# The local attention mask: written by ScalarE into PSUM instead of added by mask matmuls

### What does this kernel compute?

```python
# DEPTH = 2, HEADS = 8, DIM_HEAD = 64, WINDOW = 64; x is (8, 512, 128)
bq = q.reshape(b, h, w, WINDOW, d) * QK_SCALE          # a window of 64 queries
bk, bv = (look_around(bk), look_around(bv))            # keys: the window before and its own, 128
sim = jnp.einsum('bhwid,bhwjd->bhwij', bq, bk)
i = bt[:, :, None]
j = btk[:, None, :]                                    # -1 where there is no window before
mask = (i < j) | (i > j + WINDOW) | (j == -1)
sim = jnp.where(mask, -jnp.finfo(sim.dtype).max, sim)
attn = jax.nn.softmax(sim, axis=-1)
out = jnp.einsum('bhwij,bhwjd->bhwid', attn, bv)
```

### What does the change do?

ScalarE writes the mask for a tile (128 x 512, a copy from a constant in SBUF) into each of the two score banks once it has read the transposed probabilities out of them, and the matmuls of the scores accumulate on what stands there. The mask matmuls remain for the first tile of all. The transposes of the probabilities are issued with one start for the bank's four. ScalarE copies `kT` ahead of the first half of `PT`, where it was between the two halves. TensorE waits for the masks of a tile ahead of its scores. A constant `C_FIRST` (the mask of a sequence's first tile, both windows in one) replaces one that the layers didn't use.

```diff
@@ TensorE, transposes of the probabilities
-                                mm = pe.transpose(psS[e][:, p * P:(p + 1) * P], probs[:, e * 4 + p, :], ident)
+                                mm = pe.matmul(psS[e][:, p * P:(p + 1) * P], probs[:, e * 4 + p, :], ident,
+                                               start=(p == 0), stop=(p == 3), is_transpose=True, skip_group_check=True)
@@ TensorE, scores
                         has(pe, pt_done, G, 2 * u)
+                        if n_of(G, u):
+                            has(pe, mask_done, G, 2 * u + 2)
                         for e in range(2):
                             r = slice(e * DH, (e + 1) * DH)
-                            for win in range(2):
+                            for win in range(0 if n_of(G, u) else 2):
                                 pe.matmul(psS[e][win * WIN:(win + 1) * WIN, :], ident_b[r, r],
@@ ScalarE
-                    if b2:
-                        take_scores_T(0)
                     if b1:
                         G, u = b1
                         has(act, tk_full, G, u + 1)
                         act.activation(kT[:, :, WIN + u * P:WIN + (u + 1) * P], psW[:, :].rearrange("p (a b) -> p a b", a=4),
                                        ACT.Copy).then_inc(tk_done[0], 1)
                     if b2:
+                        take_scores_T(0)
                         take_scores_T(1)
+                    if b1:
+                        G, u = b1
+                        if n_of(G, u):
+                            at = C_MASK if u else C_FIRST
+                            for e in range(2):
+                                has(act, pt_done, b2[0], 2 * b2[1] + e + 1)
+                                act.activation(psS[e][:, :].rearrange("p (a b) -> p a b", a=4),
+                                               cst[:, at:at + P].unsqueeze(1).broadcast_to([P, 4, P]),
+                                               ACT.Copy).then_inc(mask_done[0], 1)
+                        else:
+                            act.sem_inc(mask_done[0], 2)
@@ helper: the number of a tile, over layers, sequences and tiles
+        def n_of(G, u):
+
+            return (G[0] * NB + G[1]) * NT + u
@@ constants
+    c[:, C_FIRST:C_FIRST + P] = np.where(ok & ((k >= 64) | (j >= 64)), f(0), f(-1e30))
```

More of the change, by code:

```diff
@@ L53 @@
 BATCHES = MH // HQ
-C_ID, C_CAUSAL, C_MASK, C_MASK0, C_CENTRE, C_NAT, C_OWN, C_HEADS = 0, 128, 320, 448, 576, 704, 832, 1088
+C_ID, C_FIRST, C_MASK, C_MASK0, C_CENTRE, C_NAT, C_OWN, C_HEADS = 0, 128, 320, 448, 576, 704, 832, 1088
 C_SCAN = C_HEADS + 2 * MH
@@ L876, in layers_phase @@
         top_done, less_done = counted("top_done", 8), counted("less_done", 8)
-        probs_done = counted("probs_done", 8)
+        probs_done, mask_done = counted("probs_done", 8), counted("mask_done", 8)
         pt_full, pt_done = counted("pt_full", 8), counted("pt_done", 8)
@@ L894, in layers_phase @@
             "pe": [q_full, k_full, v_full, tq_full, tk_full, sim_full, pt_full, pv_full, ot_full, f_full, out_full],
-            "act": [hT_done, h2n_first_done, sq_done, v_done, tq_done, tk_done, probs_done, pt_done, ot_done,
+            "act": [mask_done, hT_done, h2n_first_done, sq_done, v_done, tq_done, tk_done, probs_done, pt_done, ot_done,
                     h2_done, h2c_done, h2sq_done, gelu_done],
@@ L1564, in constants @@
     c[:, C_ID:C_ID + P] = j == i
-    c[:, C_CAUSAL:C_CAUSAL + 192] = np.where(64 + j % 64 > np.arange(192)[None, :], f(-1e30), f(0))
     q, k = j % 64, i
```

### What did one profiled run look like?

How to read it: one execution, slowest core, us unless ns; L and a number is a source line. 1 busy time by engine, 2 the same in 40 slices (tenths; PEclk the granted TensorE clock), 3 DMA queues, 4 the chain that set the end, 5 groups by cost and what they waited for, 6 DMA issues and landing times.

```text
span 1055.2 us, 28612 instructions
## 1 busy us (share of the span) xinstructions
PE 964.5 (91%) x10976; PEld 706.4 (67%) x10976; DVE 829.0 (79%) x1612; ACT 699.1 (66%) x1219; POOL 635.6 (60%) x504
## 2 busy tenths in 40 slices
PE   5989899999984779999999999999999999999986
PEld 2656666665663567677777777777777777777753
DVE  3587877777764688888888888888889888888852
ACT  4686687577661467776866857767767668577642
POOL 1433532542541688677877877877878778778710
PEclk9999999999997799999999999999999999999997
DMA  3300000000002110101111101101011111111000
GB/s 115 125 5 6 2 6 6 2 6 5 4 4 82 32 26 17 32 16 27 23 27 22 27 17 32 27 17 32 18 26 35 34 23 36 27 32 36 19 11 20
DMA packets 21009, 27.90 MB, mean 26 GB/s; under 512 B 3276, under 2 KB 13068, under 8 KB 20492
## 3 DMA queue, kind: packets, MB, share of 16 engines
q1 hardware_dynamic: 20876, 26.08, 9.8%
HBM read 8.28 MB, written 2.10 MB: 10 GB/s over the span
## 4 chain that ended last, share of the span: by engine, by line
PE 33%; POOL 13%; issue 10%; DVE 8%; ACT 3%; POOLq 0%; DVEq 0%; ACTq 0%
PE f_bank L1015 13%; POOL f_rnorm L1357 5%; PE f_bank L1156 4%; PE f_bank L1177 4%; PE f_bank L1057 4%; POOL f_rot L1361 3%; POOL f_rot L1349 2%; DVE f_hT_part L1399 2%; PE f_bank L1141 2%; DVE f_ssq L1487 2%; PE f_bank L1043 2%; PE f_bank L1133 2%; ACT f_probs L1264 2%; PE f_bank L1169 1%; POOL f_rstd L1335 1%
## 5 line engine op out<-in xcount | busy, mean ns | idle before, releaser
L1349 POOL TENSOR_TENSOR f_rot<-f_rot,f_by_sin 128x512 f32<-128x512 f32 x128 | 168.9, 1324 | 117.0 <-DVE f_by_sin L1480 116.9
L600 POOL TENSOR_SCALAR_AFFINE_SELECT m_AG<-m_AG 128x512 f32<-128x512 f32 x128 | 96.4, 776 | 170.9 <-DVE m_AG L762 170.9
L1357 POOL TENSOR_TENSOR f_rnorm<-f_ssq_c,f_half_neg 128x16 f32<-128x16 f32 x64 | 187.5, 2929 | 5.3
L1015 PE MATMUL f_bank<-f_wqkv_part,f_hT_part 128*128 128x512 f32 x576 | 169.9, 432 | 2.9 <-issue 2.9
L1015 PEld LDWEIGHTS f_bank<-f_wqkv_part,f_hT_part 128*128 128x128 f32 x576 | 105.7, 192 | 45.7 <-issue 27.5
L1361 POOL TENSOR_TENSOR f_rot<-f_rot,f_rnorm 128x1024 f32<-128x1024 f32 x64 | 121.8, 1904 | 9.2
L762 DVE TENSOR_TENSOR m_AG<-m_G,m_decay 128x512 f32<-128x512 f32 x128 | 82.3, 684 | 44.7 <-PE m_G L430 40.2
L1529 DVE TENSOR_REDUCE f_top<-f_bank 128x4 f32<-128x512 f32 x128 | 87.8, 686 | 26.5 <-PE f_bank L1177 26.4
L1477 DVE TENSOR_TENSOR f_rot<-f_bank,f_cos_t 128x512 f32<-128x512 f32 x128 | 87.5, 684 | 20.7 <-ACT f_sq L1257 18.3
L1257 ACT ACTIVATE f_sq<-f_bank 128x512 f32<-128x512 f32 x128 | 75.8, 592 | 36.4 <-PE f_bank L1015 29.8
L1270 ACT ACTIVATE f_V_here<-f_bank 128x512 f32<-128x512 f32 x64 | 38.3, 599 | 83.1 <-PE f_bank L1015 83.0
(11 more groups left out here) (160 smaller groups left out, 2239.8 us busy)
## 6 DMA issues: line engine op xcount, KB each, us to landing
f_V_prev<-f_V_here SPq DMA_DIRECT2D x112, 130.0 KB, 2.3
f_w<-wf SPq DMA_DIRECT2D x2, 1557.0 KB, 7.0
X<-x SPq DMA_DIRECT2D x8, 256.0 KB, 2.8
out<-X SPq DMA_DIRECT2D x8, 256.0 KB, 2.3
m_w_whole<-wm SPq DMA_DIRECT2D x1, 1096.0 KB, 6.7
const<-consts SPq DMA_DIRECT2D x1, 816.0 KB, 4.5
m_of_i<-m_cum_parts SPq DMA_DIRECT2D x48, 8.0 KB
m_of_j<-m_cum_parts SPq DMA_DIRECT2D x48, 8.0 KB
```

The costliest lines, as they stand in the source:

```text
L600: pool.affine_select(ag, ag, pattern=[[0, NT], [1, P]], compare_op=ALU.is_ge, fill=0.0, base=0, channel_multiplier=-1).then_inc(causal_don ...
L1015: mm = pe.matmul(out, stationary(a), moving(b), start=(i == 0), stop=(i == 2))
L1349: pool.tensor_tensor(rot[:, u % 2, part], rot[:, u % 2, part], by_sin[:, part], ALU.add).then_inc(rot_done[0], 1)
L1357: pool.tensor_tensor(rnorm[:, :], ssq_c[:, :], half_neg[:, :], ALU.pow).then_inc(rnorm_done[0], 1)
```

### How long did it take before?

| what | value |
|---|---|
| median of 3 runs | 1056.95 us (1053.62 to 1057.31) |
| the profiled execution: its time, its span | 1056.93 us, 1055.2 us |
| granted TensorE clock, mean over the span | 0.975 |
| busy: TensorE matmul (PE) | 964.5 us, 91% |
| busy: VectorE (DVE) | 829.0 us, 79% |
| busy: ScalarE (ACT) | 699.1 us, 66% |
| busy: GpSimd (POOL) | 635.6 us, 60% |

### Did it help?

The kernel needs nearly the same time, 0.48% more.

The kernel after took 1063.11 us, the median of 6 runs (1059.95 to 1066.15), beside 1057.49 us for the kernel before, also 6 runs. The ratio is 1.0048, with a 95% interval of 1.0025 to 1.0072: a small loss, clear of noise. (The recorded ratio is not formed as the quotient of these two medians, which is 1.0053; here and in the experiments the quotient lies inside the interval given.) The profiled execution took 1064.38 us, its span is 1062.6 us and its granted clock 0.968.

The account below looks back on a forecast made before the run. TensorE was taken to bound most of a tile, ScalarE tile 1. The terms 0.75 - 0.24 - 0.24 gave +0.27 us a sequence, times 15 full sequences +4 us: 1061 us, range 1051 to 1070 us.

Parts of the forecast that it names:

- The push of step 0: End of step 0 on ScalarE: two mask copies cost 0.95 us, less 0.24 us idle before V, pushing later work 0.71 us.
- The masks of step 1: ScalarE's masks in step 1 would end at 772.8 with the push, against scores starting at 772.02: 0.75 us lost.
- The gain of a step: TensorE without mask matmuls gains at most 0.24 us a step, where nothing else holds the scores; expected in steps 2 and 3.
- Step 0's own gain: Step 0's gain on TensorE from dropping its mask matmuls, at most 0.24 us, is swallowed by the same ScalarE chain.
- The two other ways named: Slower: VectorE's and GpSimd's chain absorbs the gain of steps 2 and 3, 1068 us; faster: slack takes up ScalarE's push, 1046 us.

### Why was the prediction right, and where its terms were off?

The forecast was 1061 us, a little slower, with 0.27 us lost per sequence; the kernel took 1063.1 us and a steady sequence, of 41.3 us before, 0.31 to 0.35 us more. The direction, the step that loses and the steps that gain were right. Three terms of the sum were off, two of them in opposite directions, so that the closeness of the total is in part luck.

A step here is the time from the start of one tile's scores on TensorE to the start of the next tile's; in step t tile t of a sequence is projected to V, K and Q. At the end of step 0 ScalarE goes on to the GELUs of the feed-forward part, which need a table load, then to the copy of V and to the exponentials of step 1. TensorE waits for the second half of these before it transposes it ("the second transposes"), and the scores of step 1 come behind that.

The main cause of the measured outcome: ScalarE's mask copies at the ends of steps 0 and 1 lie in a chain of ScalarE's work with less idle time in it than they take, and TensorE waits for that chain. With the masks by ScalarE only in steps 2 and 3 the kernel took 1053.3 us, ratio to the kernel before 0.9946 (0.9925 to 0.9967); with them only in step 0 it took 1063.6 us, ratio 1.0063 (1.0038 to 1.0088); only in step 1, 1062.1 us, ratio 1.0027 (1.0000 to 1.0055). In us per sequence these are -0.30, +0.44 and +0.31, +0.45 in sum, where the whole change is +0.35; the 0.10 us between the two are not explained by a run.

Where it goes, between fixed points of step 0 and step 1, in us. (V of step 0 starts at 755.59 in the trace before and at 759.65 after, the second transposes at 768.72 and 773.22, so that the first two figures are differences of these.)

| stretch | before | after | only step 0 | only step 1 | change, old order |
|---|---|---|---|---|---|
| V of step 0 on ScalarE to the second transposes of step 1 | 13.13 | 13.57 | 13.55 | 13.16 | 13.77 |
| second transposes to the scores of step 1 | 3.30 | 3.53 | 3.32 | 3.53 | 3.53 |

Point by point:

- **The push of step 0.** Foretold: two copies take 0.95 us, 0.24 us of idle time takes up a part, and the exponentials of step 1 come 0.71 us later. Measured: 0.44 us. The step that failed is the slack, which the prediction put at 0.24 us. It was read from the trace of the old order of copies, and the change also moved the `kT` copy, of which the prediction said nothing: with the new order alone, and no mask copies, ScalarE idled 0.46 us ahead of V. And idle time between rows understates the slack, as the row of V starts up to 0.11 us before the row ahead of it has ended when nothing holds it: from the start of the table load to V it is 3.02 us after, 3.36 us before and 3.58 us with the new order alone, so that the slack was 0.34 us in the old order and 0.56 us in the new one. The copies cost 1.02 us and not 0.95: from V of step 0 to the table load it is 6.29 us with them (759.65 to 765.94) and 5.27 us with the new order alone (758.07 to 763.34). With 0.03 us saved between V and the second transposes, 1.02 - 0.56 - 0.03 us gives the 0.44 us but for rounding. With the masks and the old order the push was 0.64 us (13.77 against 13.13) and the kernel took 1066.9 us.
- **The table load behind the copies.** It took 1.28 us and began 0.02 us after the copies had ended. The Trainium skill (ScalarE: Activation LUTs, What ACT_TABLE_LOAD costs) gives 1283 ns for the load, which this trace bears out, and about 1380 ns of drain more at each switch. This trace shows no such second part: the last mask copy's row ended at 765.92, the load's at 767.22, and the GELUs started at 767.24; the measurement decides.
- **The masks of step 1.** Foretold: they end 0.03 us behind the time at which the scores used to start, so that with the push the scores come 0.75 us late. Measured: 0.23 us from this alone, with the masks in step 1 alone and in the whole change alike. The step that failed is the time from the start of the last copy of the transposed probabilities (`PT`) to the scores: 1.58 us was reckoned and 1.77 us is what the trace shows with the masks in step 1 alone, as the hand-over to TensorE (0.14 us) was left out and the copies were taken 0.05 us short. From V of step 0 to V of step 2 two steps lost 0.72 us in the whole change (18.41 us before, 19.13 us after), where 0.75 us was foretold: 0.44 us of push, 0.23 us of masks and 0.05 us by which the scores themselves took longer. An error of -0.27 us, one of +0.20 us and the 0.05 us left out nearly cancelled.
- **The gain of a step.** Foretold: 0.24 us in steps 2 and 3. Measured: 0.18 and 0.19 us. The 0.24 us was right for the time between the start of the mask matmuls and the scores, but scores without mask matmuls ahead of them took 1.10 us in the row and not 1.04. Beside the 0.72 us lost, the two steps gave 0.37 us and not 0.48, so that the 0.27 us forecast for a sequence became 0.35. With no mask at all in any step a sequence was 0.67 us shorter, 0.17 us a step. That the four matmuls cost only 0.24 us together, at 0.40 us for one in the row, goes with their running side by side: the four together take 0.41 us in the row. The Trainium skill (TensorEngine Tiling (Array Packing), Key Properties) says that tiles of the array work independently and in parallel, and the trace agrees with it here.
- **Step 0's own gain.** Foretold: swallowed. The scores of step 0 did come 0.15 us earlier, but TensorE then waited 0.32 us for a GELU early in step 1, which it hadn't before, so nothing was left of it.
- **The two other ways named.** One was that VectorE and GpSimd absorb the gain of steps 2 and 3: then the kernel with ScalarE's masks there alone would not have been 5 us faster than the one before. The other was that slack takes up the push of step 0 in full and the end comes at 1046 us, which lay below the foretold range of 1051 to 1070 us: then the kernel with ScalarE's masks in step 0 alone would not have lost 0.6%. Slack did take up 0.56 us of it.

The two profiled executions differ by 7.4 us in span: 1.7 us ahead of the first scores, in the mixer, which the change doesn't touch; +4.45 us from the first to the last scores; and +1.2 us behind the last scores, where TensorE waited 2.06 us for the last exponentials instead of 1.69 us. The medians differ by 5.6 us, about the last two together. The 1.2 us was read from one execution of each kernel and has no experiment of its own.

### What carries over to other kernels?

An engine that is busy 66% of the span can still have no room in one step: ask in each step separately whether it idles between the new work and the next thing that another engine waits for. Here the two copies in place of the mask matmuls gained 0.2 us a sequence in each of two steps and lost 0.44 and 0.31 us when made in one of the other two alone, so the choice belongs to the step and not to the whole kernel: with ScalarE's masks in steps 2 and 3 alone the kernel is 0.5% faster than before. And allow for rows that overlap: an idle time of 0.24 us between two rows took up 0.34 us of delay here. When a change also reorders work, read the slack again for the new order, since what waited for another engine before may now be filled.

### What did the runs show of the hardware that had not been expected?

- A group of matmuls costs less when it is taken out than its place in the timeline says: the mask matmuls stood 0.24 us ahead of the scores, and the scores alone then took 0.06 us longer (1.10 against 1.04 us in the row).
- ScalarE's copies of 128x512 from SBUF into PSUM went at a slightly longer pitch than those from PSUM to SBUF: a pair took 1.13 to 1.16 us in the row against 1.10 us, and it was 1.04 to 1.07 us from the start of the pair to the next copy (775.45 to 776.49, 756.30 to 757.37) against 0.95 us (763.82 to 764.77).
- The table load didn't overlap the copy ahead of it: it began 0.02 us after the mask copies' row had ended (765.92, 765.94), where copies started 0.12 us before the row ahead had ended (763.34 + 0.60 and 763.82).
- From the end of the mask row on ScalarE to the start of the scores that waited for it, 0.14 us passed in the change and in the kernel with the masks in step 1 alone.
